# Query, key, gate and value projections as 2x2x2 block products with seven products in place of eight

## The chip, the core and the metric

The kernel runs on one core of a Trainium2 chip. The metric is the device time of one launch in microseconds. TensorE (PE) multiplies, VectorE (DVE) and ScalarE (ACT) work elementwise and read PSUM, GpSimd (POOL) works elementwise in SBUF and issues indirect DMAs, SyncE (SP) issues the other DMAs.

## The reference, cut to what matters

Per token (64 x 32 tokens of width 512): a 32x32 mixing matrix chosen by condition, then linear attention with 32 heads of 128 in blocks of 32, gated and normalised, then a feed-forward part with low-rank additions and a last linear layer with binarised weights. All of it is float32.

```python
qkv = jax.nn.silu(hidden_states @ qkv_w.T)          # q, k, v per head
...
scores = jnp.einsum('bhnd,bhmd->bhnm', cq, ck) * diag_decay
intra = jnp.einsum('bhnm,bhmd->bhnd', scores, cv)
...
xf = xf * jax.lax.rsqrt(jnp.mean(xf * xf, axis=-1, keepdims=True) + EPS)
gate = jax.nn.sigmoid(hidden_states @ gate_w.T)
...
x = x + _L0_attn_ref(_L0_cond_ref(x, ...), ...)
x = x + _L0_ffn_ref(_L0_cond2_ref(x, ...), ...)
```

A sequence has 32 tokens, one block, so no state is carried and only the inner part of the attention is computed.

## The kernel before

Every float32 matmul is made of three passes over operands that are split in a high and a low part (`three`, lines 227 to 231): high by high, high by low, low by high. Activations lie as `hx_hi` and `hx_lo`, 128 partitions by 4 blocks of the width by 2048 tokens, and stay for the whole attention. Weights come head by head into `raw`; ACT copies them to `w_hi` (line 684) and DVE subtracts to get `w_lo` (line 874).

The attention stage runs over 128 units, 32 heads by 4 chunks of 512 tokens, in a loop whose body is two heads. In a unit, PE makes the query, key and gate projections (4 blocks x 3 passes = 12 matmuls of 512 columns each into one PSUM bank), the scores, the product with the values (`attend`, line 439) of the unit before, and four output projections of the unit before (`project_out`, 3 passes each). The value projection of two heads is made in the even head's units with 256 columns a matmul (48 of them). ACT turns each finished bank into `qt`, `kt`, `vt`, `tg`, and squares the attended value; DVE masks the scores, multiplies by the gate (line 923), splits the result (`go_hi`, `go_lo`), and adds each output projection into `acc` (line 937), and the squares into `sq_acc` (line 932). POOL only loads a mask per head (line 310). The order on each engine is the order of the code; engines are held together by counting semaphores.

After the attention come a transition (norm, the residual, ranks of the low-rank parts, and the split of the new activations, on POOL at line 348) and 44 feed-forward units.

## Time and profile before

| | |
|---|---|
| median of 3 runs | 2596.49 us (2594.88 to 2597.59) |
| profiled execution | 2596.92 us, span 2595.2 us |
| PE busy | 2567.3 us, 99% of the span |
| DVE, ACT, POOL busy | 48%, 25%, 7% |
| granted TensorE clock | 0.999 |

Busy time of PE counts from a matmul's issue to its modelled end, and the next one is issued long before that. The start column of the timeline tells the pace. DMA moves 36 GB/s in the mean.

### The profile page before, as it was taken

To read this page: it belongs to the slowest core of one execution; us is meant where nothing else is said; L and a number is where in the kernel's file an instruction comes from. 1 tells how busy PE (TensorE), PEld (TensorE's weight loads), DVE (VectorE), ACT (ScalarE), POOL (GpSimd) and SP (SyncE) were. 2 spreads that over 40 slices of the span, in tenths; PEclk is the share of its full clock that TensorE was granted. 3 is DMA by queue.
4 is the path that set the end of the run, shared out by engine and by line. 5 is a ranking of instruction groups with operands and counts; after the bars stand their busy time and mean duration, and the time that the engine had idled before them with its cause. 6 is when DMAs were issued, how large, how long until landed. Compare 5 with 4: busy or idle time off the path is not lost.

```text
span 2595.2 us, 41665 instructions
## 1 busy us (share of the span) xinstructions
PE 2567.3 (99%) x17320; PEld 2159.6 (83%) x17320; DVE 1238.1 (48%) x1870; ACT 643.6 (25%) x1105; POOL 182.1 (7%) x185
## 2 busy tenths in 40 slices
PE   7999999999999999999999999999999999999998
PEld 7888888888888888888888888888888788888887
DVE  4434343434343534343444444343435865555558
ACT  3222222222222222222222222222222422222223
POOL 4000000000000000000000000000000631111111
PEclk9999999999999999999999999999999999999999
DMA  3000000001010001010000010000002221212122
GB/s 129 18 26 18 26 22 26 18 26 30 14 30 18 26 18 31 13 31 18 26 18 27 18 30 18 26 18 26 22 6 82 86 80 56 57 54 58 50 68 73
DMA packets 39482, 93.53 MB, mean 36 GB/s; under 512 B 6320, under 2 KB 6704, under 8 KB 38192
## 3 DMA queue, kind: packets, MB, share of 16 engines
q1 hardware_dynamic: 30384, 65.37, 8.2%
q0 software_dynamic: 8960, 25.98, 3.5%
q8 instruction: 128, 2.10, 0.3%
q14 instruction: 10, 0.08, 0.0%
HBM read 87.13 MB, written 4.19 MB: 35 GB/s over the span
## 4 chain that ended last, share of the span: by engine, by line
PE 96%; DVE 3%; issue 0%; DMA 0%; ACT 0%; POOL 0%; SPq 0%; ACTq 0%; DVEq 0%
PE bank L229 30%; PE bank L231 29%; PE bank L230 29%; PE bank L439 4%; PE bank L491 2%; PE bank L414 1%; DVE acc L997 1%; PE bank L559 0%; PE bank L644 0%; DVE res L1138 0%; DVE td L1098 0%; DVE acc L990 0%; DVE res L1136 0%; DVE acc L937 0%; DVE sq_acc L985 0%
## 5 line engine op out<-in xcount | busy, mean ns | idle before, releaser
L229 PE MATMUL bank<-hx_hi,w_hi 128*128 128x512 f32 x1536 | 615.3, 401 | 0.0
L231 PE MATMUL bank<-hx_hi,w_lo 128*128 128x512 f32 x1536 | 608.2, 396 | 0.0
L230 PE MATMUL bank<-hx_lo,w_hi 128*128 128x512 f32 x1536 | 608.1, 396 | 0.0
L937 DVE TENSOR_TENSOR acc<-acc,bank 128x512 f32<-128x512 f32 x512 | 351.9, 688 | 472.3 <-PE bank L231 469.7
L923 DVE SCALAR_TENSOR_TENSOR t<-tg,bank 128x512 f32<-128x512 f32 x128 | 88.0, 688 | 646.0 <-ACT sq L707 646.0
L231 PEld LDWEIGHTS bank<-hx_hi,w_lo 128*128 128x128 f32 x1536 | 289.2, 188 | 70.7
L230 PEld LDWEIGHTS bank<-hx_lo,w_hi 128*128 128x128 f32 x1536 | 289.5, 188 | 62.1 <-issue 0.5
L229 PEld LDWEIGHTS bank<-hx_hi,w_hi 128*128 128x128 f32 x1536 | 289.1, 188 | 61.5 <-issue 0.5
L229 PE MATMUL bank<-v_hi,hx_hi 128*128 128x256 f32 x1024 | 294.4, 288 | 1.5 <-DVE hx_lo L894 1.5
L231 PE MATMUL bank<-v_hi,hx_lo 128*128 128x256 f32 x1024 | 288.9, 282 | 0.0
L230 PE MATMUL bank<-v_lo,hx_hi 128*128 128x256 f32 x1024 | 288.0, 281 | 0.0
L229 PE MATMUL bank<-go_hi,w_hi 128*128 128x512 f32 x512 | 216.0, 422 | 0.3 <-DVE acc L937 0.3
L230 PE MATMUL bank<-go_lo,w_hi 128*128 128x512 f32 x512 | 202.0, 394 | 0.0
L231 PE MATMUL bank<-go_hi,w_lo 128*128 128x512 f32 x512 | 201.8, 394 | 0.0
L714 ACT ACTIVATE qt<-bank 128x512 f32<-128x512 f32 x128 | 76.4, 597 | 500.0 <-PE bank L231 500.0
L229 PEld LDWEIGHTS bank<-v_hi,hx_hi 128*128 128x128 f32 x1024 | 193.0, 188 | 4.5 <-DVE hx_lo L894 1.7
L230 PEld LDWEIGHTS bank<-v_lo,hx_hi 128*128 128x128 f32 x1024 | 193.9, 189 | 2.8
L231 PEld LDWEIGHTS bank<-v_hi,hx_lo 128*128 128x128 f32 x1024 | 192.1, 188 | 0.0
L701 ACT ACTIVATE vt<-bank 128x512 f32<-128x512 f32 x128 | 76.5, 598 | 464.6 <-PE bank L231 464.6
L310 POOL DMA_DIRECT2D mb<-misc_dram x32 | 17.2, 538 | 1837.2 <-DVE go_lo L929 1837.2
L730 ACT ACTIVATE tg<-bank 128x512 f32<-128x512 f32 x128 | 76.5, 598 | 280.0 <-PE bank L231 280.0
L229 PE MATMUL bank<-hx_hi,fw_hi 128*128 128x512 f32 x352 | 143.4, 407 | 2.3 <-DVE fw_lo L1046 2.1
(123 smaller groups left out, 3512.0 us busy)
## 6 DMA issues: line engine op xcount, KB each, us to landing
raw<-head_w_dram SPq DMA_DIRECT2D x128, 256.0 KB, 2.7
fraw<-ffn_w_dram SPq DMA_DIRECT2D x33, 256.0 KB, 2.7
raw_v<-v_w_dram SPq DMA_DIRECT2D x16, 512.0 KB, 4.1
acc<-x_tok_dram SPq DMA_DIRECT2D x4, 1024.0 KB, 8.7
out_dram<-res SPq DMA_DIRECT2D x16, 256.0 KB, 2.0
lt<-x_t_dram SPq DMA_DIRECT2D x3, 1024.0 KB, 7.6
mb<-misc_dram POOLq DMA_DIRECT2D x32, 64.5 KB, 2.1
lraw<-b_w_dram,fidx POOLq DMA_INDIRECT x88, 3.0
```

The source lines that it names most:

```text
L229: pe.matmul(dst, w_h, x_h, start=first, stop=False)
L230: pe.matmul(dst, w_h, x_l, start=False, stop=False)
L231: return pe.matmul(dst, w_l, x_h, start=False, stop=last)
L414: mm = pe.matmul(bank_mix(n)[:, col(t)], x_tiles[:, c * TPC + t, col(k)], mixw[:, c * TPC + t, :], start=True, stop=True)
L439: mm = pe.matmul(bank_o[:, col(t)], vt[:, c * TPC + t, col(par)], sm[:, col(t)], start=True, stop=True)
L491: mm = pe.matmul(bank_s[b * SEQ:(b + 1) * SEQ, col(t, SEQ)], kt[:, at], qt[:, at], start=True, stop=True)
L701: act.activation(vt[:, c * TPC + 2 * half:c * TPC + 2 * half + 2, :], bank_v[:, :].rearrange("p (t n) -> p t n", t=2), ACT.Silu).then_inc( ...
L714: act.activation(qt[:, :], bank_q[:, :], ACT.Silu).then_inc(q_sil, 1)
L730: act.activation(tg[:, :], bank_g[:, :], ACT.Tanh, scale=0.5).then_inc(g_tanh, 1)
L923: dve.scalar_tensor_tensor(out=t1[:, :], in0=tg[:, :], scalar=1.0, in1=bank_o[:, :], op0=ALU.add, op1=ALU.mult).then_inc(t1_done, 1)
L937: dve.tensor_tensor(acc[:, n, ck(c)], acc[:, n, ck(c)], bank_out[n % 2][:, :], ALU.add).then_inc(out_acc, 1)
L997: dve.tensor_tensor(at, at, x_c[c], ALU.add).then_inc(x1_done, 1)
```

## The change

Each projection becomes a block product. Two output blocks of 128 (the gates of two heads, or one head's query and key, or for values two pairs of heads) by two chunks of 512 tokens, over two halves of the width, make a 2x2x2 product of blocks, and the scheme needs seven block products, P1 to P7, in place of eight. A product is 2 x 3 matmuls of 512 columns (12 of 256 for values). Tokens go in two halves of 1024, so that the right factors of all seven products (`t_hi`, `t_lo`) lie in SBUF for a half; the mixed activations of the other half are spilled to DRAM and read back, and all weights are loaded and prepared twice.

A *set* is one such projection. Eight sets make one group of four heads: G01, V0, V1, Q0, Q1, G23, Q2, Q3 (gates of two heads, two token quarters of the values of four, query and key of each of four), and there are 128 sets. POOL forms four sums of weight blocks per set in place (`sums`); ACT copies the seven blocks in three pieces of 512, 512 and 768 columns (`left_hi`), DVE subtracts (`left_lo`); the table `LEFT` says in which slot of which earlier set. A set has three PSUM banks of its own roles "a", "b", "c". ACT copies three intermediate results out (`snap_copy`, after P1, P5 and P6), DVE adds a bank and a snap for three of the four results (`join`, after P2, P7 and P3), ACT applies the function (`form`). P6, P7 and P3 wait for snaps, P4 for the second join, P5 and P2 for joins of the set before.

Scores follow P5 and P6, attends P7 and P4 in sets Q1, G23, Q3 and the next G01 (`after`); output projections, now of two heads summed in one PSUM group (two x 3 matmuls), follow the first four products in Q2, Q3 and the next V0 and V1. Squares are summed by POOL (`add_square`), no longer by DVE. The second attend of a head waits for the first step of the gate (`t1_done`) of the first. The transition is made in two stages, the second one behind the first two feed-forward units; the first half's activations are spilled and read back there. PE's code is written out without loops.

```diff
+CPH = NC // 2
+QUADS = HEADS // 4
+SETS = 8 * QUADS
+NSETS = 2 * SETS
+P1, P5, P6, P2, P7, P3, P4 = range(7)
+PLACE = [0, 1, 3, 2, 4, 5, 6]
...
+G01, V0, V1, Q0, Q1, G23, Q2, Q3 = range(8)
...
+LEFT = [[(1, 0, "a"), (1, 1, "b"), (1, 2, "c"), (2, 0, "d"), (2, 1, "e")],
+        [(1, 2, "first")],
+        [(1, 0, "c"), (1, 1, "d")],
+        [(0, 2, "first"), (1, 0, "a"), (1, 1, "b"), (1, 2, "c")]
+        ] + 4 * [[(1, 0, "a"), (1, 1, "b"), (1, 2, "d")]]
...
-            def project(par, part, c, dst, done):
-                for k in range(KH):
-                    mm = three(pe, dst[:, :], w_hi[par][:, part, col(k)], w_lo[par][:, part, col(k)],
-                               hx_hi[:, k, ck(c)], hx_lo[:, k, ck(c)], k == 0, k == KH - 1)
-                mm.then_inc(done, 1)
-
...
+            def sums(w):
+                r = raw[:, w % 2]
+                a11, s1, a12, s2, a21, s4, a22 = (r[:, i, :] for i in range(7))
+                pool.wait_ge(ld_raw[w % 2], 16 * (w // 2) + 16)
+                pool.tensor_tensor(s1, a21, a22, ALU.add).then_inc(s_sum, 1)
+                pool.wait_ge(s_sum, 4 * w + 1)
+                pool.tensor_tensor(a21, a11, a21, ALU.subtract).then_inc(s_sum, 1)
+                pool.tensor_tensor(s2, s1, a11, ALU.subtract).then_inc(s_sum, 1)
+                pool.wait_ge(s_sum, 4 * w + 3)
+                pool.tensor_tensor(s4, a12, s2, ALU.subtract).then_inc(s_sum, 1)
...
+            def product(n, j):
...
+                if j in (P1, P6, P7):
+                    pe.wait_ge(s_lo_done, 3 * (n - pos + 2 if pos in (V0, V1) else n) + GROUP_OF[j] + 1)
+                if j == P1 and n >= 2:
+                    pe.wait_ge(formed, 4 * (n - 2) + 4)
+                if j == P5 and n >= 1:
+                    pe.wait_ge(joined, 3 * (n - 1) + 1)
+                if j == P6:
+                    pe.wait_ge(snapped, 3 * n + 1)
+                if j == P2 and n >= 1:
+                    pe.wait_ge(joined, 3 * (n - 1) + 3)
+                if j == P7:
+                    pe.wait_ge(snapped, 3 * n + 3)
+                if j == P3:
+                    pe.wait_ge(snapped, 3 * n + 2)
+                if j == P4:
+                    pe.wait_ge(joined, 3 * n + 2)
+                opens = j in (P1, P5, P2)
...
+                else:
+                    for k in range(2):
+                        mm = three(pe, dst[:, :], s_hi[:, n % 2, PLACE[j], col(k)],
+                                   s_lo[:, n % 2, PLACE[j], col(k)], t_hi[:, j, k, :], t_lo[:, j, k, :],
+                                   opens and k == 0, k == 1, True)
+                mm.then_inc(p_done, 1)
...
+            def after(n, j):
...
+                if h is not None and j in (P5, P6):
+                    score(h, j - P5)
+                if outs and j < KH:
+                    project_out(*outs, j)
...
+                if h is not None and j in (P7, P4):
+                    attend(h, int(j == P4))
...
+            def left_hi(w, g):
...
+                if w >= 2:
+                    act.wait_ge(p_done, 7 * released_by(w - 2) + GROUP_END[g] + 1)
+                act.activation(s_hi[:, w % 2, GROUPS[g], :], raw[:, w % 2, GROUPS[g], :], ACT.Copy
+                               ).then_inc(s_hi_done, 1)
...
+            def snap_copy(n, i):
...
+                act.activation(snap[:, i, :], bank_of(n, "bcb"[i])[:, :], ACT.Copy).then_inc(snapped, 1)
...
+            def left_lo(w, g):
+                dve.wait_ge(s_hi_done, 3 * w + g + 1)
+                dve.tensor_tensor(s_lo[:, w % 2, GROUPS[g], :], raw[:, w % 2, GROUPS[g], :],
+                                  s_hi[:, w % 2, GROUPS[g], :].bitcast(F32), ALU.subtract
+                                  ).then_inc(s_lo_done, 1)
...
+            def join(n, i):
...
+                j, role, part = [(P2, "a", 0), (P7, "b", 1), (P3, "c", 2)][i]
...
+                dve.tensor_tensor(dst, src, add, ALU.add).then_inc(joined, 1)
```

On ACT, before, one unit (an odd head's second chunk; `sq` is the square):

```order
L714 ACTIVATE qt<-bank 128x512 [waits q_done]
L707 ACTIVATE sq<-bank 128x512 [waits sq_added,o_done]
L684 ACTIVATE w_hi<-raw 128x512 [waits ld_w2]
L726 ACTIVATE kt<-bank 128x512 [waits k_done]
L730 ACTIVATE tg<-bank 128x512 [waits t1_done,g_done]
```
and now a set Q1 (first the snap after P1; `qk` is written by `form`, `s_hi` are weights of the next set):

```order
L961 ACTIVATE snap<-bank 128x512 [waits joined,p_done]
L946 ACTIVATE s_hi<-raw 128x512 [waits p_done,s_sum]
L961 ACTIVATE snap<-bank 128x512 [waits joined,p_done]
L946 ACTIVATE s_hi<-raw 128x512 [waits p_done,s_sum]
L961 ACTIVATE snap<-bank 128x512 [waits joined,p_done]
L976 ACTIVATE qk<-qk 128x512 [waits joined]
L946 ACTIVATE s_hi<-raw 128x768 [waits p_done,s_sum]
L976 ACTIVATE qk<-qk 128x512 [waits joined]
L981 ACTIVATE sq<-bank 128x512 [waits sq_added,o_done]
L976 ACTIVATE qk<-qk 128x512 [waits joined]
L976 ACTIVATE qk<-bank 128x512 [waits p_done]
```
The weight copy of 768 columns stands between the first two forms, and the square behind the second one, ahead of the last two.

On DVE, before, the head of a unit:

```order
L923 SCALAR_TENSOR_TENSOR t<-tg,bank 128x512 [waits sq_done,g_tanh]
L926 TENSOR_SCALAR go_hi<-t,mb 128x512 [waits t1_done]
L929 SCALAR_TENSOR_TENSOR go_lo<-t,mb,go_hi 128x512 [waits goh_done]
L932 TENSOR_TENSOR sq_acc<-sq_acc,sq 128x512
L873 ISA
L874 TENSOR_TENSOR w_lo<-raw,w_hi 128x512 [waits wh_done]
```
and now the set Q1, from its first weight difference (`s_lo`) over the masks (`sm`) and two joins (`qk` from a bank and a snap) to the gate:

```order
L1240 TENSOR_TENSOR s_lo<-raw,s_hi 128x512 [waits s_hi_done]
L1270 TENSOR_TENSOR sm<-bank,mb 128x512 [waits o_done,ld_m0,s_done]
L1240 TENSOR_TENSOR s_lo<-raw,s_hi 128x512 [waits s_hi_done]
L1270 TENSOR_TENSOR sm<-bank,mb 128x512 [waits o_done,ld_m0,s_done]
L1262 TENSOR_TENSOR qk<-bank,snap 128x512 [waits snapped,p_done]
L1240 TENSOR_TENSOR s_lo<-raw,s_hi 128x768 [waits s_hi_done]
L1262 TENSOR_TENSOR qk<-bank,snap 128x512 [waits snapped,p_done]
L1288 SCALAR_TENSOR_TENSOR t<-tg,bank 128x512 [waits go_done,formed,sq_done]
L1300 TENSOR_SCALAR go_hi<-t,mb 128x512 [waits t1_done,out_done]
```
The 768-wide difference stands between the first two joins; the gate, on which the second attend waits, stands behind the second. In a set G01 DVE has, first the gate of the head before:

```order
L1288 SCALAR_TENSOR_TENSOR t<-tg,bank 128x512 [waits go_done,formed,sq_done]
L1300 TENSOR_SCALAR go_hi<-t,mb 128x512 [waits t1_done,out_done]
L1302 SCALAR_TENSOR_TENSOR go_lo<-t,mb,go_hi 128x512 [waits goh_done]
L1240 TENSOR_TENSOR s_lo<-raw,s_hi 128x512 [waits s_hi_done]
L1270 TENSOR_TENSOR sm<-bank,mb 128x512 [waits o_done,ld_m1,s_done]
L1240 TENSOR_TENSOR s_lo<-raw,s_hi 128x512 [waits s_hi_done]
L1246 TENSOR_TENSOR wo_lo<-raw_o,wo_hi 128x1024 [waits wo_hi_done]
L1270 TENSOR_TENSOR sm<-bank,mb 128x512 [waits o_done,ld_m1,s_done]
L1240 TENSOR_TENSOR s_lo<-raw,s_hi 128x768 [waits s_hi_done]
L1262 TENSOR_TENSOR tg<-bank,snap 128x512 [waits snapped,p_done]
L1240 TENSOR_TENSOR s_lo<-raw,s_hi 128x512 [waits s_hi_done]
L1262 TENSOR_TENSOR tg<-bank,snap 128x512 [waits snapped,p_done]
```
Two more weight differences and that of the output weights (`wo_lo`) have come ahead of the gate.

On POOL the loop of the attention stage held, before, only loads of masks:

```order
L318 ISA
L310 ISA [waits go_done]
L310 DMA mb<-misc_dram 128x129
L310 ISA [waits go_done]
L310 DMA mb<-misc_dram 128x129
L318 REGISTER_ALU
L318 COMPARE_AND_BRANCH
```
and now, for each set, the four sums (`raw`, 128x256 each) and in the mean one square to add:

```order
L490 TENSOR_TENSOR sq_acc<-sq_acc,sq 128x512 [waits sq_added,sq_done] x2
L474 TENSOR_TENSOR raw<-raw 128x256 [waits ld_raw1]
L476 TENSOR_TENSOR raw<-raw 128x256 [waits s_sum]
L477 TENSOR_TENSOR raw<-raw 128x256
L479 TENSOR_TENSOR raw<-raw 128x256 [waits s_sum]
L490 TENSOR_TENSOR sq_acc<-sq_acc,sq 128x512 [waits sq_added,sq_done] x2
```
Four to six two-input instructions per set stand where POOL had none; the mask loads have gone to SP.

## Rows read from the trace of the kernel before

**Rows 1.** The page: busy time by engine, and granted clock in 40 slices

```profile
PE 2567.3 (99%) x17320; PEld 2159.6 (83%) x17320; DVE 1238.1 (48%) x1870; ACT 643.6 (25%) x1105; POOL 182.1 (7%) x185
...
PEclk9999999999999999999999999999999999999999
```
**Rows 2.** The page: chain that ended last, shares by engine

```profile
PE 96%; DVE 3%; issue 0%; DMA 0%; ACT 0%; POOL 0%; SPq 0%; ACTq 0%; DVEq 0%
```
**Rows 3.** Groups by line and shape, PE: names, count, busy us, mean ns, idle

```profile
L229 PE MATMUL bank<-hx_hi,w_hi 128*128 128x512 f32 x1536 | 615.3, 401 | 0.0
...
L229 PE MATMUL bank<-v_hi,hx_hi 128*128 128x256 f32 x1024 | 294.4, 288 | 1.5 <-DVE hx_lo L894 1.5
...
L229 PE MATMUL bank<-go_hi,w_hi 128*128 128x512 f32 x512 | 216.0, 422 | 0.3 <-DVE acc L937 0.3
```
**Rows 4.** Timeline of one steady unit: start us, duration us, engine, line, names

```profile
1000.60 1.05 PE L439 MATMUL bank<-sm,vt 128*128 128x128 f32 x8
...
1000.80 0.60 ACT L714 ACTIVATE qt<-bank 128x512 f32<-128x512 f32 x1 [5.59 <-PE bank L231]
...
1002.20 0.39 PE L229 MATMUL bank<-hx_hi,w_hi 128*128 128x512 f32 x1
...
1002.40 0.69 DVE L923 SCALAR_TENSOR_TENSOR t<-tg,bank 128x512 f32<-128x512 f32 x1 [3.73 <-ACT sq L707]
...
1004.32 0.68 DVE L932 TENSOR_TENSOR sq_acc<-sq_acc,sq 128x512 f32<-128x512 f32 x1
...
1006.88 0.40 PE L231 MATMUL bank<-hx_hi,w_lo 128*128 128x512 f32 x1
...
1013.31 1.05 PE L439 MATMUL bank<-sm,vt 128*128 128x128 f32 x8
```
**Rows 5.** Timeline of the start

```profile
11.58 6.59 PE L414 MATMUL bank<-mixw,acc 128*128 128x128 f32 x32 [11.58 <-DVE mixw L889]
...
19.65 0.39 PE L229 MATMUL bank<-v_hi,hx_hi 128*128 128x256 f32 x1 [1.48 <-DVE hx_lo L894]
...
20.11 0.28 PE L229 MATMUL bank<-v_hi,hx_hi 128*128 128x256 f32 x1
...
22.14 0.29 PE L231 MATMUL bank<-v_hi,hx_lo 128*128 128x256 f32 x1
...
34.02 0.46 PE L491 MATMUL bank<-qt,kt 128*32 128x32 f32 x32
```
**Rows 6.** Groups by line and shape, other engines

```profile
L937 DVE TENSOR_TENSOR acc<-acc,bank 128x512 f32<-128x512 f32 x512 | 351.9, 688 | 472.3 <-PE bank L231 469.7
...
L874 DVE TENSOR_TENSOR w_lo<-raw,w_hi 128x512 fp32r<-128x512 f32 x128 | 87.3, 684 | 0.0
...
L684 ACT ACTIVATE w_hi<-raw 128x512 fp32r<-128x512 f32 x128 | 79.3, 622 | 0.3 <-DMA raw<-head_w_dram 0.3
...
L1032 DVE TENSOR_TENSOR rk_lo<-lt,rk_hi 128x1024 fp32r<-128x1024 f32 x4 | 4.8, 1223 | 3.0 <-ACT rk_hi L791 3.0
...
L791 ACT ACTIVATE rk_hi<-lt 128x1024 fp32r<-128x1024 f32 x4 | 4.1, 1053 | 0.0
```
**Rows 7.** Timeline where DVE and POOL meet, in the transition and near the end

```profile
2019.42 1.28 DVE L937 TENSOR_TENSOR acc<-acc,bank 128x512 f32<-128x512 f32 x2
...
2064.05 5.00 DVE L1046 TENSOR_TENSOR fw_lo<-fraw,fw_hi 128x512 fp32r<-128x512 f32 x1
...
2017.41 6.53 POOL L348 TENSOR_TENSOR hx_lo<-acc,hx_hi 128x2048 fp32r<-128x2048 f32 x1 [29.27 <-ACT hx_hi L752]
...
2063.62 4.88 POOL L348 TENSOR_TENSOR hx_lo<-acc,hx_hi 128x2048 fp32r<-128x2048 f32 x1
...
2543.94 6.03 DVE L1098 TENSOR_TENSOR td<-td,const 128x512 f32<-128x512 f32 x1
...
2544.46 4.95 POOL L399 TENSOR_TENSOR rk_lo<-acc,rk_hi 128x512 fp32r<-128x512 f32 x4
```
**Rows 8.** Windows: busy us (count) of PE, PEld, DVE, ACT, POOL in the transition

```profile
1980.00:2080.00 100.00, 93.98 (x558) 76.45 (x548) 81.08 (x75) 40.44 (x55) 47.49 (x24) 1.00 0.33 113
```

More of the change, by code:

```diff
@@ L35 @@
 TPC = NT // P
-BPC = NT // SEQ
 HEADS, D = 32, 128
@@ L42 @@
 HD = HEADS * D
-UNITS = HEADS * NC
 FUNITS = FC * NC
-Q, K, G, O = range(4)
 GB = P // RANK
@@ new lines, in score @@
+            def score(h, c):
+                u = 2 * h + c
+                pe.wait_ge(formed, 4 * qk_set(h) + 4)
+                wait(pe, masked, u)
+                for t in range(TPC):
+                    for b in range(P // SEQ):
+                        at = slice(t * P + b * SEQ, t * P + (b + 1) * SEQ)
+                        mm = pe.matmul(bank_s[b * SEQ:(b + 1) * SEQ, col(t, SEQ)], qk[:, 1, c, at],
+                                       qk[:, 0, c, at], start=True, stop=True)
+                mm.then_inc(s_done, 1)
@@ L498, in _ @@
-            mix(0)
-            pe.wait_ge(mix_lo, KH)
-            unit(0, 0)
-            for c in range(1, NC):
-                mix(c)
-            pe.wait_ge(mix_lo, 2 * KH)
-            unit(0, 1, mixing=True)
-            for i in range(HEADS // 2 - 1):
-                for j in range(2, 10):
-                    unit(i, j)
-            def sum_squares(c):
-                pe.wait_ge(sq_added, LAST + c + 1)
-                wait(pe, ms_done, c)
-                pe.matmul(bank_v[:, :], ones[:, :], sq_acc[:, ck(c)], start=True, stop=True
-                          ).then_inc(ss_done, 1)
@@ new lines, in tail @@
+            def tail(half):
+                last = HEADS * (half + 1) - 1
+                pair = last // 2
+                n = SETS * (half + 1)
+                project_out(pair - 1, 1, 0)
+                project_out(pair - 1, 1, 1)
+                score(last, 0)
+                project_out(pair - 1, 1, 2)
+                score(last, 1)
+                project_out(pair - 1, 1, 3)
+                attend(last, 0)
+                if half == 0:
+                    product(n, P1)
+                else:
+                    transpose_a(0)
+                attend(last, 1)
+                if half == 0:
+                    product(n, P5)
+                for k in range(KH):
+                    project_out(pair, 0, k)
+                if half == 1:
+                    transpose_a(1)
+                    sum_squares(2, bank_s)
+                    rank(0)
+                for k in range(KH):
+                    project_out(pair, 1, k)
+                if half == 1:
+                    sum_squares(3, bank_o)
+                    for g in range(1, 4):
+                        if g < 3:
+                            transpose_a(g + 1)
+                        rank(g)
@@ new lines, in one_set @@
+            def one_set(n):
+                h, before = head_at(n), head_at(n - 1) if n % SETS else None
+                if before is not None:
+                    square(2 * before + 1)
+                prepare(n, "first")
+                if n != SETS:
+                    snap_copy(n, 0)
+                    mixed_out(n, 0)
+                    prepare(n, "a")
+                    snap_copy(n, 1)
+                else:
+                    for j in (P6, P2, P7, P3, P4):
+                        right_hi(1, j)
+                    prepare(n, "a")
+                mixed_out(n, 1)
+                prepare(n, "b")
+                if n % 8 == Q0:
+                    out_hi(n // 8 * 2)
+                if n % 8 == G01 and n % SETS:
+                    out_hi(n // 8 * 2 - 1)
+                snap_copy(n, 2)
+                mixed_out(n, 2)
+                prepare(n, "c")
+                if n == SETS - 1:
+                    right_hi(1, P1)
+                form(n, 0)
+                mixed_out(n, 3)
+                prepare(n, "d")
+                form(n, 1)
+                prepare(n, "e")
+                if h is not None:
+                    square(2 * h)
+                form(n, 2)
+                form(n, 3)
@@ L1077, in funit @@
                                   ).then_inc(fal_done, 1)
+            for k in range(KH):
+                add_out(PAIRS - 1, 0, k)
+            mean(2, bank_s)
+            mask_ranks(0)
+            for k in range(KH):
+                add_out(PAIRS - 1, 1, k)
+            mask_ranks(1)
+            mean(3, bank_o)
+            mask_ranks(2)
+            mask_ranks(3)
             ranks_lo(0)
```

1274 lines of the change are left out of this document (781 added, 493 removed).

## Prediction

> **What bounds the kernel now.** I read the busy table first, then the granted clock by slices, then the chain of work that ended last. TensorE (PE) is busy 99% of the span at full clock, VectorE (DVE) 48%, ScalarE (ACT) 25%, GpSimd (POOL) 7% [rows 1]; the chain is PE for 96% of it [rows 2]. So the kernel is as long as its PE instruction stream, and each matmul taken out is worth one issue interval, not one "mean ns": matmuls overlap, so the 401 ns of the grouped rows [rows 3] count twice. The interval comes from the timeline of a steady unit. Between the rows at 1002.20 and 1006.88 lie 20 issues of 128x512 matmuls: 4.68/20 = 0.234 us [rows 4]. Seventeen issues of the value projection's 128x256 matmuls take 2.03 us, 0.119 us each [rows 5]. A whole unit without values, from one attend to the next, is 12.71 us [rows 4]; 48 x 0.234 = 11.23 of it is three-pass matmuls, so score and attend cost 1.48 together (I use 0.58 and 0.90).
>
> **What the change takes off PE.** The query, key and gate projections are three groups (one per pass) of 1536 matmuls [rows 3], 4608; after, 96 sets x 7 products x 2 k x 3 passes = 4032. That is 576 x 0.234 = 134.8 us. Values are three groups of 1024 [rows 3], 3072; after, 32 sets x 84 = 2688: 384 x 0.119 = 45.9 us. The output projection keeps its 1536 matmuls (two heads now share a PSUM group, which halves DVE's adds, not PE's work). Score, attend, mixing and the whole feed-forward part keep their counts. **Gain if PE never waits: 180.7 us.** Eight sets, one group of four heads over 1024 tokens, then hold 6 x 42 x 0.234 + 2 x 84 x 0.119 + 96 x 0.234 + 8 x 1.48 = 113.3 us of PE; there are 16 such groups.
>
> **Busy sums of the other engines are no bound.** Per eight sets, with 0.60 to 0.62 a 512-wide ACT pass, 0.69 a DVE one, 1.05 and 1.22 for 1024 columns [rows 4, 6] and 0.84 and 0.95 in between for 768 (estimates from these): ACT has 24 snaps, 32 forms, 8 squares, 16 + 8 weight copies and two output-weight copies, 57 us; DVE has 24 weight differences, 24 joins, 16 adds, 8 masks, 8 gates of 1.92 (1002.40 to 1004.32 [rows 4]) and two output-weight differences, 69 us; POOL has 32 sums, which no row shows (four 512-wide subtractions in a row take 4.95 [rows 7], 1.24 each, so between 0.62 and 1.24; I take 0.7, nearer to the half since the work is by column), and 8 squares of 1.24, 32 us. All are under 113. Before, each result of PE had most of a unit in which to be used. Now P6, P7, P3 and P4 of a set wait for copies and sums of the same set's earlier products.
>
> **The chain inside a set.** A reader of a finished product starts 0.20 us after PE has issued the next work (attend at 1000.60, ACT at 1000.80 [rows 4]). Let P2 start at 0 in a set that carries a head but no output projections (the second query-key set, Q1, and the second gate set, G23; the order rows are of Q1). P2 is seen at 1.60; first join 0.69, first form 0.60, 768-wide weight copy 0.84 (it stands behind that form on ACT), its difference 0.95 (it stands ahead of the second join on DVE), second join 0.69: 5.37. PE wants P4 after P2, P7, attend and P3, at 3 x 1.40 + 0.90 = 5.10, so it waits 0.3. Then second form 0.60, square 0.60, gate value 0.69 give 7.26 for the second attend, which PE wants at 5.4 + 1.4 = 6.8: another 0.5. **0.8 us in Q1; about 1.0 in G23**, which inherits ACT's lag (the square behind the last form).
> In the first gate set (G01) DVE is the late one. The square of the head before ends some 2.1 us into the set; then DVE has, in order, a gate 1.92, difference 0.65, mask 0.65, difference 0.65, output-weight difference 1.2, mask 0.65, difference 0.95, join 0.69, a wait of 1.2 for form and copy, difference 0.65, join 0.69: 12.0. PE wants P4 at 6 x 1.40 + 2 x 0.58 + 0.90 = 10.5: 1.5 late, and the second attend 1.1 more. **2.6 us.** In the first query-key set (Q0) the 1.05 us output-weight copy stands ahead of the third snap: P7 and P4 lose **0.4**. The other four sets have four output projections of 1.40 between their products, which cover the same chains. Sum 4.8 us per group of eight, x 16 = **77 us**.
>
> **POOL against DVE.** The sums put a long row of two-input POOL instructions beside DVE for the first time. The trace has such meetings: a DVE difference of the form that takes 0.68 elsewhere [rows 6] took 5.00 when it began 0.4 us behind a POOL subtraction of 4.88, and a DVE product took 6.03 beside four POOL subtractions in a row of 4.95; DVE adds that read PSUM kept 1.28 for two beside a 6.53 us POOL one [rows 7]. So differences (two SBUF inputs) are held, joins, adds and masks are not. In G01 the square's add and the four sums start together with DVE's gate: three or four DVE instructions are held there, in Q0 one, in Q1 and G23 half of one each. At 0.7 a meeting that is 1.8 + 0.7 + 0.4 + 0.4 = 3.3 us a group, 53 us in all; the bound below is 0 (DVE comes first), the bound above is rival C. I take half, **27 us**, because some held work has slack (masks are wanted late) and either engine may come first.
> The Trainium skill ("SBUF — State Buffer", Who interferes with whom) says that a DVE instruction with two SBUF inputs and a GpSimd instruction that reads SBUF exclude each other, the later one blocked until the first finishes. The 5.00 agrees; by that wording a meeting costs one POOL instruction, and the sum below would end at most 26 us higher, at 2570. The 6.03 shows more than the wording, a wait through four instructions, and the row decides.
>
> **The three seams.** Start: PE now mixes two chunks first, and seven right factors of 1024 columns are summed (4 x 1.22 on DVE), copied (1.05) and split (7 x 1.22), largely in turn. From the first mixing at 11.6 [rows 5] I get P1 at 19, P4 at 39 and the second set at 41.5, of which 8 mixes (twelve take 10.9 [rows 5], so 7.3) and 9.8 are work: 24.4 idle against 13.1 now (first projection at 19.65 less 6.6 of mixing [rows 5]). **+11.** Middle: the same factors again, under 11.2 us of output projections, with eight adds between them on DVE; the outputs and P4 of the first set of the second half wait **9** by the same durations. End: the transition now has 6.0 us of PE idle in 100 [rows 8]; loading the accumulator back and the two-stage ranks: **+4** (0 to 15, no row shows the reload).
>
> **Sum**, against the profiled execution's 2596.92 (0.43 above the median of the runs): 2596.9 - 180.7 + 77 + 27 + 24 = **2544 us**, 2.0% faster.
>
> **Rivals.**
> B, the waits are hidden: ACT and DVE overlap consecutive instructions better than my row by row sum, and only the seams and some 30 us of waits stay: 2597 - 181 + 54 = 2470. For it: my chain misses PE's wish by 0.3 to 0.5 us in places, a few tens of ns a hop; against: G01's list alone is over by 1.5.
> C, slower: a held DVE instruction waits for the whole run of sums, as the 6.03 row shows, in G01 (1.24 + 2.8) and in Q0 (2.8): 6.8 x 16 = 109 us on top of the 77, 2597 - 181 + 77 + 109 + 24 = 2626. It decides from 157 us of waits in all, 9.8 a group of eight. For it: the row; against: each sum after a semaphore wait opens a gap in which DVE can slip in, and the four of the row had none.
> D, the change doesn't do what it says: the interval is set by something other than the count (open PSUM groups that change banks every six matmuls, PE code without loops), so that PE stays at its old length: 2597 or above. Against: passes change bank within a unit now without a longer interval [rows 4].
>
> **Chances.** Forecast 0.55 (2500 to 2600), B 0.19, C 0.18, D 0.08. About 0.2% is what a measurement of this kernel can tell from no change. Faster: nearly all of the forecast and B, 0.73; within: the edge of the forecast and of D, 0.06; slower: C and the rest of D, 0.21. The range goes from B's time to C's, with the tails beyond them left out: 2470 to 2630.
>
> **What would show it.** PE matmuls fewer by 960 and the interval still 0.234 and 0.119: if not, D. PE idle between 77 and 130 us over the attention stage, most of it ahead of P4 (released by the second join), ahead of attend (by the gate's first step), most in every eighth set. DVE differences with a mean well over 0.68 and single ones of 1.4 and more beside POOL sums: over 1 us more on the mean, C; none, B. A first set ending near 41 us. The forecast fails if PE waits for weights (sums or their load come late), which I hold covered by two sets of lead, or if forms lag so far that scores wait.

## The result: slower by 1%, where 2% faster was forecast

| | before | after |
|---|---|---|
| median, beside each other on one chip | 2596.52 us (4 runs) | 2621.34 us (4 runs) |
| ratio, 95% interval | | 1.0095 [1.0077, 1.0112] |
| profiled execution | 2596.92 us, span 2595.2 | 2619.25 us, span 2617.4 |
| mean granted clock | 0.999 | 0.980 |

The page of after: busy time by engine, granted clock in 40 slices, chain of work that ended last (they answer to [rows 1, 2]).

```profile
PE 2438.4 (93%) x16360; PEld 2025.6 (77%) x16360; DVE 1570.6 (60%) x2140; ACT 1038.2 (40%) x1759; POOL 785.6 (30%) x789
...
PEclk9999999999999999999999999999999899999999
...
PE 68%; DVE 16%; issue 10%; ACT 6%; DMA 0%; DVEq 0%; POOL 0%; ACTq 0%; SPq 0%
```

The 960 matmuls are gone, 17320 to 16360, and PE's share of the chain has fallen from 96% to 68%: PE now waits. DVE is busy for 60% of the span, which by itself looks harmless. Where PE waits is in the list of waits of after (engine, line, awaited work: us in total, times, longest).

```profile
PE bank L665 <- DVE sm L1270: 71.8, 31, 2.4
PE bank L677 <- DVE t L1288: 31.9, 49, 3.2
```

The first row is the second score of a head, which waits for the first mask: 31 times (in the 14 G01 sets that carry a head, in the 16 G23 sets and in one Q1 set), 2.3 us each in the mean. The second is the second attend, which waits for the gate's first step. Joins hardly show.

One G01 set in the timeline (start, duration, engine, line; in brackets the idle time before and what ended it). It begins at 1404.15 and ends at 1421.71.

```profile
1406.71 0.69 DVE L1288 SCALAR_TENSOR_TENSOR t<-tg,bank 128x512 f32<-128x512 f32 x1 [1.67 <-ACT sq L981]
...
1406.76 1.29 POOL L490 TENSOR_TENSOR sq_acc<-sq_acc,sq 128x512 f32<-128x512 f32 x1 [3.39 <-ACT sq L981]
...
1407.06 0.46 PE L665 MATMUL bank<-qk 128*32 128x32 f32 x32
...
1407.51 0.83 DVE L1300 TENSOR_SCALAR go_hi<-t,mb 128x512 fp32r<-128x512 f32 x1
...
1408.01 0.92 POOL L474 TENSOR_TENSOR raw<-raw 128x256 f32<-128x256 f32 x1
...
1408.37 1.11 DVE L1302 SCALAR_TENSOR_TENSOR go_lo<-t,mb,go_hi 128x512 fp32r<-128x512 f32 x1
...
1409.01 1.06 POOL L476 TENSOR_TENSOR raw<-raw 128x256 f32<-128x256 f32 x1
...
1409.40 1.21 DVE L1240 TENSOR_TENSOR s_lo<-raw,s_hi 128x512 fp32r<-128x512 f32 x1
...
1410.03 1.17 POOL L477 TENSOR_TENSOR raw<-raw 128x256 f32<-128x256 f32 x1
...
1410.54 0.68 DVE L1270 TENSOR_TENSOR sm<-bank,mb 128x512 f32<-128x512 f32 x1
1411.14 0.68 DVE L1240 TENSOR_TENSOR s_lo<-raw,s_hi 128x512 fp32r<-128x512 f32 x1
1411.28 1.13 POOL L479 TENSOR_TENSOR raw<-raw 128x256 f32<-128x256 f32 x1
...
1411.36 0.46 PE L665 MATMUL bank<-qk 128*32 128x32 f32 x32 [2.25 <-DVE sm L1270]
1411.73 1.75 DVE L1246 TENSOR_TENSOR wo_lo<-raw_o,wo_hi 128x1024 fp32r<-128x1024 f32 x1
...
1412.31 0.41 PE L350 MATMUL bank<-t_hi,s_lo 128*128 128x512 f32 x1
...
1412.94 0.63 PE L349 MATMUL bank<-t_lo,s_hi 128*128 128x512 f32 x1
```

Read DVE from top to bottom: gate, its two output parts, a weight difference, the first mask. The first scores are there at 1407.52, but the mask starts at 1410.54, behind the work that stands ahead of it in the code, and PE, with the second scores due, stands for 2.25 us. Then PE's matmuls slow down: that of 1412.31 takes 0.41 us, that of 1412.94 takes 0.63. The windows show why (us; busy us and count of PE, PEld, DVE, ACT, POOL; granted clock, DMA share, GB/s).

```profile
1397.00:1404.00 7.00, 7.00 (x39) 6.02 (x38) 4.76 (x7) 2.48 (x4) 1.29 (x1) 1.00 0.22 75
1412.55:1415.95 3.40, 3.40 (x10) 2.62 (x9) 3.00 (x4) 0.36 (x1) 0.00 (x0) 0.50 0.43 125
```

After the wait the granted clock is 0.50, 1.2 GHz, and before it 1.00, 2.4 GHz. That happens in all 14 G01 sets that carry a head and in 5 of the 16 G23 sets; in the other 11 G23 sets the clock stays at 1.00 behind a wait that is as long.

**The account.** PE's instructions come in a known order, so each product, score and attend can be given its time from its own start to the next one's, less 0.2335 us a 512-column matmul, 0.1194 a 256-column one, 0.48 a score and 0.90 an attend. What is left over is waiting, or slow clock. Means over the 13 groups of eight sets away from the seams, us; values within 0.1 are the account's noise.

| kernel | G01: first snap (P6) | first mask (2nd score) | second join (P4) | gate (2nd attend) | other, mostly half clock | G01 in all | G23 | Q1 | V0 |
|---|---|---|---|---|---|---|---|---|---|
| after | -0.1 | 2.5 | 0.1 | 1.0 | 1.6 | 5.0 | 4.0 | 1.0 | 0.6 |
| second score bank | -0.1 | 0.2 | 3.6 | 1.3 | 0.7 | 5.7 | 2.6 | 1.0 | 0.9 |
| first mask early | -0.1 | 0.2 | 3.7 | 1.3 | 0.4 | 5.6 | 3.5 | 1.0 | 0.4 |
| no sums | -0.1 | 1.6 | 0.8 | 1.3 | 0.0 | 3.6 | 2.8 | 1.0 | 0.0 |
| late pieces | 1.3 | 3.2 | 0.1 | 0.0 | 1.4 | 6.0 | 4.6 | -0.1 | 0.4 |
| bank + late pieces | 1.3 | 0.2 | 0.1 | 0.4 | 0.1 | 2.1 | 0.6 | -0.1 | 0.9 |
| the same, outputs placed | 0.4 | 0.2 | 0.1 | 0.1 | -0.1 | 0.7 | 0.5 | -0.1 | 0.2 |

The other four sets of a group (V1, Q0, Q2, Q3) are within 0.3 of their issue time in every one. So after waits 5.0 + 4.0 + 1.0 + 0.6, less 0.2 in the others, 10.4 us a group; 136 over the 13 groups, and at the same rate (the first gate set of each half carries no head) 21 in the other three, 157 in all. From 180.7 saved and a span longer by 22.2 there remain 22.2 + 180.7 - 157 = 46 us for the seams. (This takes the attention of before at the account's intervals as well. Its trace lies some 17 us above them, so the seams may cost up to 63.)

### The profile page after: what moved, and what is told of

Its sections match the earlier page's. It is cut to its first block, busy times and chain, and to the rows that moved or that the text cites. A ratio compares the mean times of both kernels' runs of the same rounds, so it can differ in the third digit from the quotient of the medians.

```text
span 2617.4 us, 41354 instructions
## 1 busy us (share of the span) xinstructions
PE 2438.4 (93%) x16360; PEld 2025.6 (77%) x16360; DVE 1570.6 (60%) x2140; ACT 1038.2 (40%) x1759; POOL 785.6 (30%) x789
## 4 chain that ended last, share of the span: by engine, by line
PE 68%; DVE 16%; issue 10%; ACT 6%; DMA 0%; DVEq 0%; POOL 0%; ACTq 0%; SPq 0%
PE bank L348 21%; PE bank L350 20%; PE bank L349 20%; DVE t L1288 3%; DVE go_hi L1300 2%; DVE qk L1262 2%; ACT s_hi L946 2%; DVE s_lo L1240 2%; ACT sq L981 2%; PE bank L677 2%; PE bank L665 1%; DVE tg L1262 1%; PE bank L781 1%; DVE sm L1270 1%; DVE go_lo L1302 1%
## 5 line engine op out<-in xcount | busy, mean ns | idle before, releaser
L348 PE MATMUL bank<-t_hi,s_hi 128*128 128x512 f32 x1344 | 567.1, 422 | 23.8 <-DVE tg L1262 6.2
L349 PE MATMUL bank<-t_lo,s_hi 128*128 128x512 f32 x1344 | 539.0, 401 | 0.0
L350 PE MATMUL bank<-t_hi,s_lo 128*128 128x512 f32 x1344 | 538.7, 401 | 0.0
L1240 DVE TENSOR_TENSOR s_lo<-raw,s_hi 128x512 fp32r<-128x512 f32 (+1 forms) x384 | 333.7, 870 | 211.1 <-ACT s_hi L946 209.3
L348 PEld LDWEIGHTS bank<-t_hi,s_hi 128*128 128x128 f32 x1344 | 260.8, 194 | 104.0 <-issue 16.4
L350 PEld LDWEIGHTS bank<-t_hi,s_lo 128*128 128x128 f32 x1344 | 260.3, 194 | 59.0
L349 PEld LDWEIGHTS bank<-t_lo,s_hi 128*128 128x128 f32 x1344 | 261.8, 195 | 46.1
L946 ACT ACTIVATE s_hi<-raw 128x512 fp32r<-128x512 f32 (+1 forms) x384 | 267.7, 698 | 0.0
L348 PE MATMUL bank<-s_hi,t_hi 128*128 128x256 f32 x896 | 255.8, 285 | 3.3 <-ACT snap L961 1.7
L349 PE MATMUL bank<-s_lo,t_hi 128*128 128x256 f32 x896 | 253.5, 283 | 0.0
```

Source lines behind the costliest of these rows:

```text
L348: pe.matmul(dst, w_h, x_h, start=first, stop=False, skip_group_check=open_bank)
L349: pe.matmul(dst, w_h, x_l, start=False, stop=False, skip_group_check=open_bank)
L350: return pe.matmul(dst, w_l, x_h, start=False, stop=last, skip_group_check=open_bank)
L946: act.activation(s_hi[:, w % 2, GROUPS[g], :], raw[:, w % 2, GROUPS[g], :], ACT.Copy).then_inc(s_hi_done, 1)
L1240: dve.tensor_tensor(s_lo[:, w % 2, GROUPS[g], :], raw[:, w % 2, GROUPS[g], :], s_hi[:, w % 2, GROUPS[g], :].bitcast(F32), ALU.subtract).th ...
```

## The experiments

Theory A: in G01 and G23 DVE's list of work is longer than PE's set, and PE meets that at whichever of its waits comes first. Theory B: the single score bank and the mask's place behind other work are the cause by themselves. Theory C: POOL's sums hold DVE, and that sets the time. Later runs add theory E: each edit only moves the wait, which turns up at a third place. A question beside them is what the half clock costs.

### A bank of its own for the second score

`own` is true for the second chunk in G01, Q1 and G23; the bank is one of the output projections', free there.

```diff
-                wait(pe, masked, u)
+                if own:
+                    free_bank(h)
+                else:
+                    wait(pe, masked, u)
...
-                        mm = pe.matmul(bank_s[b * SEQ:(b + 1) * SEQ, col(t, SEQ)], qk[:, 1, c, at],
+                        mm = pe.matmul(bank[b * SEQ:(b + 1) * SEQ, col(t, SEQ)], qk[:, 1, c, at],
```

> One edit: in G01, Q1 and G23 sets the second chunk's scores go into a bank of the output projections that is free there, so TensorE no longer waits for the first mask before them. The trace of after books 2.5 us a set in G01 and 2.6 in G23 to that wait, about 82 us over 16 groups of eight sets, and some 31 us more to the half clock behind it. Theory A (VectorE's list of work in these sets is too long, TensorE meets it at whichever wait comes first): the waits turn up again at the first attend, the join before P4 and the gate before the second attend; only 30 to 55 us are gained, 2566 to 2591. Theory B (the single score bank is the cause by itself): all of it goes, about 110 us, 2510. Theory C (VectorE held by GpSimd's sums sets the time): no change, 2615 to 2625.

Measured: 2608.06 us, ratio to before 1.0044 [1.0027, 1.0060]. Some 13 us came back, far less than even theory A had set down. The timeline of this kernel, the same G01 set:

```profile
1417.83 0.68 DVE L1277 TENSOR_TENSOR tg<-bank,snap 128x512 f32<-128x512 f32 x1
...
1418.56 0.80 PE L348 MATMUL bank<-t_hi,s_hi 128*128 128x512 f32 x1 [3.39 <-DVE tg L1277]
```

PE now stands 3.39 us ahead of P4 for the second join, and its list of waits has turned over: no row of `sm`, and instead

```profile
PE bank L348 <- DVE tg L1277: 79.2, 32, 5.7
```

The set has become 17.80 us long, from 17.56. The wait has moved, as A says; B, with 2510, has fallen. A's size was wrong: a G01 set lost 0.7 us, and what was gained is G23's alone (4.0 to 2.6 us a set).

### The first mask early in DVE's order

`early` is true in G01 and G23; the gate's three steps are divided so that its output parts come behind the mask.

```diff
-                if before is not None:
+                early = before is not None and h is not None
+                if early:
+                    gate_value(2 * before + 1)
+                    mask(2 * h)
+                    gate_parts(2 * before + 1)
+                elif before is not None:
                     gate(2 * before + 1)
                 prepare(n, "first")
                 added(n, 0)
                 prepare(n, "a")
-                if h is not None:
+                if h is not None and not early:
                     mask(2 * h)
```

> VectorE's order alone: in G01 and G23 the first mask goes ahead of the two output parts of the head before and ahead of the first weight difference; nothing else moves. Theory A: the wait for the first mask goes (2.5 and 2.6 us a set), and as much as with the second score bank turns up before P4, since the list has the same length: 2600 to 2612. Theory B (the mask's place in the order and the single bank are the cause): 80 to 115 us gained, 2505 to 2540.

Measured: 2614.62 us, 1.0071 [1.0054, 1.0087], 2.6 us beyond A's range and 75 from B's. The mask is on time, and 3.7 us stand before P4. This is the same wait reached by another edit: the list has the same length, only its order differs.

### Late pieces: less in the list of G01

```diff
-LEFT = [[(1, 0, "a"), (1, 1, "b"), (1, 2, "c"), (2, 0, "d"), (2, 1, "e")],
-        [(1, 2, "first")],
+LEFT = [[(1, 0, "a"), (2, 0, "b")],
+        [(0, 1, "first"), (1, 1, "first"), (0, 2, "a"), (1, 2, "b")],
...
-        [(0, 2, "first"), (1, 0, "a"), (1, 1, "b"), (1, 2, "c")]
-        ] + 4 * [[(1, 0, "a"), (1, 1, "b"), (1, 2, "d")]]
+        [(0, 2, "first"), (1, 0, "a"), (1, 1, "b"), (1, 2, "f")]
+        ] + 4 * [[(1, 0, "a"), (1, 1, "b"), (1, 2, "f")]]
...
-                if n % 8 == G01 and n % SETS:
-                    out_lo(n // 8 * 2 - 1)
...
+                if n % 8 == Q3 and (n + 1) % SETS:
+                    out_lo(n // 8 * 2 + 1)
```

(Slot "f" stands behind the gate on DVE and behind the square on ACT. With it, the counts of finished copies and differences become one semaphore for each piece, since the order of the pieces is no longer the same everywhere, and `out_hi` moves as `out_lo` does.)

> The weight differences and roundings for the two sets behind G01 are spread: G01 keeps two of its five pieces, V0 takes four, the third piece of a head set goes behind that set's gate, and the conversion of the odd pair's output weights moves from G01 to the end of Q3. The score bank stays single. Theory A: VectorE has 4.1 us less to do in a G01 set ahead of its last join and 1.0 less ahead of the join in Q1 and G23, so the waits at P4 and at the second attend go (36 and 12 us) and part of the wait for the first mask stays, since the gate of the head before still stands ahead of the mask: 50 to 100 us gained, 2520 to 2570. Theory B: only the waits behind the score go, 10 to 30 us gained, 2590 to 2610. Theory C: no change, 2615 to 2625.

Measured: 2615.73 us, 1.0073 [1.0057, 1.0090], all but no gain, and a miss for A as written. The time lies in C's range, 2615 to 2625, but not because nothing changed. The second join and the gate are now on time in G01, G23 and Q1, just as A has it (0.1 us or less, from 1.0 in Q1). (Of the waits set down, the 36 us are the second attend's and the 12 those of P4: 2.4 and 0.8 us a group by the account.) But the mask is no earlier, and in G01 the wait for it grew to 3.2 us: ScalarE makes the output weights' rounding (1.05 us) ahead of the square that starts the gate, and DVE their difference (1.23 us) ahead of the gate. The rounding also stands ahead of the first snap of G01, so that P6 now waits 1.3 us for that snap (in the second row below). And the granted clock falls in every G23 set too, where PE waits 0.4 us for the first snap and 2.7 for the mask. PE's waits:

```profile
PE bank L667 <- DVE sm L1274: 83.2, 32, 3.2
PE bank L349 <- ACT snap L963: 31.6, 31, 2.9
```

### Both together

The second score bank and the late pieces in one kernel, with the first mask where after has it.

> The second score bank and the late pieces together. Each alone gave 13 and 5 us because the wait moved: with the second bank it stands before P4 (3.6 us in G01, 1.8 in G23), with the late pieces before the second score (3.2 and 2.7). Theory A (VectorE has more to do between these points than TensorE's set is long): with both exits closed the list fits, G01 keeps about 1 us a set, G23 0.5, Q1 none, of 10 us a group some 8 go: 2480 to 2510. Theory E (each edit only moves the wait, and it turns up at a third place, the first attend or the next set's P1): 2590 to 2610. Theory C: 2600 to 2610.

Measured: 2506.87 us, 0.9659 [0.9643, 0.9675], inside A's range and far below those of E and C (from 2590 and 2600 up). Edits worth 13 and 6 us alone, by the ratios, are worth 113 together. The G01 set of the same place is 14.61 us long, by the windows:

```profile
1328.73:1343.34 14.61, 12.99 (x125) 10.07 (x124) 11.01 (x16) 6.88 (x12) 7.34 (x6) 1.00 0.25 83
```

DVE's busy time there is 11.01 us, in after 13.17, and the granted clock 1.00. PE's own issue in such a set is 12.6 us by the account's intervals (7 products, 2 scores, 2 attends): in after DVE has more to do than that, here less.

### The early mask with the late pieces

The diffs of the early mask and of the late pieces in one kernel.

> Late pieces and the early first mask, with the single score bank of the kernel after. Theory A: as with the second bank and late pieces, 2480 to 2510: the mask then ends before the second score is due and the joins come on time. Theory B: like the early mask alone, at most 20 us better than that. Theory E: 2590 to 2610.

Measured: 2520.44 us, 0.9705 [0.9689, 0.9721], 10 us above A's range, far below B's (some 2595). The single score bank can stay if the mask comes first and the list fits. 2.7 us a G01 set are left, against 2.1 with the second bank. So neither theory is enough alone. The list has to fit, since the early mask alone gave little. And what PE wants early may not stand late in it: with the late pieces alone DVE is busy for 11.81 us of a G01 set, less than PE's 12.6, and PE still stood 3.2 us for the mask.

### Without POOL's sums

```diff
-                if n + 2 < NSETS:
-                    sums(n + 2)
...
+                sp.dma_start(raw[:, w % 2, 1:6:2, :], set_w[w % SETS][:, 0:3, :]).then_inc(ld_raw[w % 2], 16)
...
-                act.wait_ge(s_sum, 4 * w + [1, 3, 4][g])
+                act.wait_ge(ld_raw[w % 2], 32 * (w // 2) + 32)
```

> GpSimd's four sums of weight blocks a set are left out; the three blocks of sums are filled by a second load of the same weights, so the output is not the reference's. VectorE's differences should fall back to their undisturbed length (684 ns for 512 columns, 487 for the gate's first part, 751 for its second), about 0.84 us a set or 108 us of VectorE time. Theory C (the hold sets the time): 60 to 110 us gained, 2510 to 2560. Theory A (the length of VectorE's list, of which holds are a part, in G01 and G23 some 1 to 2 us a set): 25 to 60 us, 2560 to 2595, and the waits for the first mask shrink by about 1 us but stay. Theory B: within 10 us, since one bank still serializes the two scores.

Measured: 2566.81 us, 0.9891 [0.9874, 0.9907], 53 us less than after by the ratios. DVE's groups of after (line, operation, shape, count, busy us, mean ns, idle before), whole run:

```profile
L1240 DVE TENSOR_TENSOR s_lo<-raw,s_hi 128x512 fp32r<-128x512 f32 x256 | 202.8, 793 | 126.7 <-ACT s_hi L946 126.6
...
L1240 DVE TENSOR_TENSOR s_lo<-raw,s_hi 128x768 fp32r<-128x768 f32 x128 | 131.1, 1024 | 84.4 <-ACT s_hi L946 82.7
...
L1302 DVE SCALAR_TENSOR_TENSOR go_lo<-t,mb,go_hi 128x512 fp32r<-128x512 f32 x128 | 117.4, 917 | 4.5
L1300 DVE TENSOR_SCALAR go_hi<-t,mb 128x512 fp32r<-128x512 f32 x128 | 101.5, 793 | 13.5
...
L1246 DVE TENSOR_TENSOR wo_lo<-raw_o,wo_hi 128x1024 fp32r<-128x1024 f32 x32 | 48.7, 1521 | 3.9 <-ACT wo_hi L954 3.9
```

and without the sums:

```profile
L1226 DVE TENSOR_TENSOR s_lo<-raw,s_hi 128x512 fp32r<-128x512 f32 x256 | 175.5, 686 | 124.6 <-ACT s_hi L932 124.1
...
L1226 DVE TENSOR_TENSOR s_lo<-raw,s_hi 128x768 fp32r<-128x768 f32 x128 | 122.3, 955 | 84.5 <-ACT s_hi L932 82.7
...
L1286 DVE TENSOR_SCALAR go_hi<-t,mb 128x512 fp32r<-128x512 f32 x128 | 100.9, 788 | 13.5
L1288 DVE SCALAR_TENSOR_TENSOR go_lo<-t,mb,go_hi 128x512 fp32r<-128x512 f32 x128 | 96.1, 751 | 4.5
...
L1232 DVE TENSOR_TENSOR wo_lo<-raw_o,wo_hi 128x1024 fp32r<-128x1024 f32 x32 | 41.2, 1288 | 4.0 <-ACT wo_hi L940 4.0
```

The sums cost DVE 27.3 + 8.8 + 21.3 us in the first three of these groups and 7.5 in the output weights' differences, 65 in all. Its list is shorter by that, the wait for the mask falls from 2.5 to 1.6 us and stays, and the half clock is gone from the G01 sets. One of them, by the windows:

```profile
1367.79:1383.91 16.12, 13.17 (x125) 10.08 (x124) 11.73 (x18) 8.57 (x15) 2.58 (x2) 1.00 0.32 106
```

That is theory A with the holds as part of the list; the time lies in A's range, 7 us short of C's.

And the same edit on top of the second bank and the late pieces:

> The run before (second score bank, late pieces) without GpSimd's sums; the blocks of sums are filled by a second load, so the output is not the reference's. Theory A: once VectorE's list fits its sets, its holds are covered, and leaving the sums out is worth 0 to 20 us against the run with both. Theory C (a hold costs its own time wherever the list stands): the 54 us of the run without sums alone come again, 2430 to 2460.

Measured: 2483.30 us, 0.9568 [0.9552, 0.9584], 24 us less than with the sums: close above A's 0 to 20 and less than half of C's 54, the gain that it had alone. A hold has no price of its own. It costs what the list it stands in makes of it.

### What the half clock costs

Twice, once with after's order and once with late pieces, unused matmuls fill the wait:

```diff
+                if h is not None and j == P6 and n % 8 in (G01, G23):
+                    free_bank(h)
+                    for _ in range(16):
+                        pe.matmul(bank_x0[:, 0:2 * P], t_hi[:, P6, 0, 0:P], t_hi[:, P6, 1, 0:2 * P],
+                                  start=True, stop=True)
```

> Sixteen extra matmuls of 256 columns, which compute nothing that is used, go ahead of the second scores in G01 and G23 sets, 1.8 us in the shadow of the wait there. Theory A and B alike: no wait is shorter by it. If the half granted clock that is seen behind this wait follows from TensorE's standing still, the clock stays up and 25 to 31 us come back, 2590 to 2597. If the low clock has another cause, or costs nothing on the path, the time stays: 2617 to 2626; where the wait is shorter than 1.8 us the extra matmuls cost up to 5 us.

Measured: 2613.80 us, 1.0074 [1.0057, 1.0091], 5 to 8 us less than after, not 25 to 31, and hardly more than the intervals can tell. The clock does stay up. The G01 set of after, by the windows:

```profile
1404.15:1421.71 17.56, 14.49 (x125) 11.29 (x124) 13.17 (x18) 8.57 (x15) 6.78 (x6) 0.90 0.23 69
```

and of this kernel:

```profile
1403.36:1420.93 17.57, 15.07 (x141) 12.13 (x140) 13.17 (x18) 8.59 (x15) 6.79 (x6) 1.00 0.21 69
```

Clock 0.90 and 1.00, DVE 13.17 and 13.17, length 17.56 and 17.57. With the clock up PE reaches the join's wait sooner and stands there 1.2 us longer (1.3, from 0.1), and 0.3 longer ahead of the second attend. The half clock, to which the account books 1.6 us of each G01 set, lies beside DVE's list.

> Late pieces with the single score bank, and the sixteen unused matmuls ahead of the second score in G01 and G23. With after's own order the fill kept the clock up and gave 7 us, because the joins came no sooner. With late pieces nothing waits behind the stretch of half clock, which is 6.8 us a group in that trace, 3.4 us lost. If the half clock costs its own length once nothing behind it waits (theory A's reading): 45 to 55 us gained on late pieces alone, 2560 to 2571. If it costs nothing on the path: 2610 to 2616.

Measured: 2563.71 us, 0.9871 [0.9854, 0.9887], 52 us less than late pieces alone. A G01 and a G23 set of late pieces alone, by the windows:

```profile
1403.79:1422.39 18.60, 14.28 (x126) 11.39 (x124) 11.81 (x17) 6.91 (x12) 7.31 (x6) 0.91 0.20 65
1353.35:1370.53 17.18, 14.29 (x126) 11.39 (x124) 10.84 (x16) 6.70 (x12) 6.63 (x6) 0.90 0.10 32
```

and with the fill:

```profile
1365.72:1382.75 17.03, 14.58 (x141) 12.29 (x140) 11.82 (x17) 6.92 (x12) 7.36 (x6) 1.00 0.21 71
1317.29:1332.45 15.16, 14.57 (x141) 12.29 (x140) 10.41 (x16) 6.70 (x12) 6.64 (x6) 1.00 0.13 36
```

The set behind the wait no longer ends on DVE's list, and so what the slow stretch adds to the matmuls is lost: the two pairs of sets differ by 1.57 us and 2.02, and 14 G01 sets with a head and 16 G23 sets make 54 of it. Of the 2.02 some 0.4 is not the clock: the wait for the mask is shorter there (2.2 us, from 2.7), since `go_lo` is not held (0.75 us in the mean, 1.13 with the late pieces alone). This also says why late pieces alone gained nothing: what the list gave back, the longer waits and the clock took.

### A version that beats both

```diff
                 snap_copy(n, 2)
+                if n % 8 == G01 and n % SETS:
+                    out_hi(n // 8 * 2 - 1)
...
                 join(n, 1)
+                if n % 8 == G01 and n % SETS:
+                    out_lo(n // 8 * 2 - 1)
...
+                if n % 8 == V0:
+                    prepare(n, "first")
```

(On top of the second bank and the late pieces, whose lines at Q3's end go; in V0 the pieces now stand between the gate's first step and its output parts.)

> The version with the second score bank and the late pieces, with three more moves that its trace asks for: the rounding of the odd pair's output weights from Q3's end to G01 behind the third snapshot (ScalarE stands in front of the first snapshot with it, 1.3 us a set before P6), its difference from ahead of G01's mask to behind the second join, and in V0 the two first differences ahead of the output parts (P6 waits 0.8 us for them). Theory A: of the 2.1 us that G01 and the 0.9 that V0 still wait, 2 to 2.6 go, 32 to 42 us: 2465 to 2475. Theory E (the wait turns up before P4 or the first attend instead): within 10 us of 2507.

Measured: 2476.43 us, 0.9539 [0.9524, 0.9555], 4.6% faster than before, 1 us above A's range, far below E's (within 10 us of 2507), and 120 us below the kernel before. The page (busy times, chain):

```profile
PE 2388.2 (97%) x16360; PEld 2009.6 (81%) x16360; DVE 1543.1 (62%) x2140; ACT 1028.7 (42%) x1759; POOL 753.0 (30%) x789
...
PE 81%; DVE 9%; issue 5%; ACT 4%; DMA 0%; POOL 0%; ACTq 0%; DVEq 0%; SPq 0%
```

and the same G01 set, by the windows:

```profile
1308.24:1321.48 13.24, 12.82 (x126) 10.14 (x124) 11.23 (x16) 6.88 (x12) 6.63 (x6) 1.00 0.18 58
```

The same matmuls as in after and all but the same work on DVE (1543 us of it against 1571): 145 us lie in where DVE's and ScalarE's work stands, and in one PSUM bank.

## Why the prediction was wrong, step by step

**The gain on PE: right.** 960 matmuls fewer, and the four sets without waits run at the interval of 0.234 and 0.119 us. The 180.7 us are there, and rival D (the change doesn't do what it says) is out. The last version shows 120 of them as a result.

**The chain inside a set: right where it was drawn, and one wait was not drawn.** Q1 was put at 0.8 us and measures 1.0, in the places named, ahead of P4 (0.3) and of the second attend (0.7). G23's same two places were put at 1.0 and measure 0.4 + 0.7, the second attend in G01 at 1.1 and measures 1.0, Q0 at 0.4 and measures 0.2. The failed step is the list of G01, and the words "about 1.0 in G23". The list ran from gate to last join and was held against P4 and the second attend alone. It had the first mask in it, ending 2.1 + 1.92 + 0.65 + 0.65 = 5.3 us into the set by its own durations, and the second scores, which wait for that mask, are due after three products and a score, 3 x 1.40 + 0.58 = 4.8. It was not held against them because, in the prediction's words, "masks are wanted late". The wait of the `score` function on `masked` stood in the code before as after; before, a unit's other work covered it. It costs 2.5 and 2.6 us a set, where these durations alone would give 0.5. The rest is that the list runs late and slowly. In the G01 set above the gate starts 2.6 us into the set in place of 2.1, `go_hi` takes 0.83 us, `go_lo` 1.11 and the difference 1.21, and the mask ends at 7.1. In the kernel before the gate's two output parts took less, and a difference 0.68 [rows 6]:

```profile
L929 DVE SCALAR_TENSOR_TENSOR go_lo<-t,mb,go_hi 128x512 fp32r<-128x512 f32 x128 | 96.1, 751 | 4.6
...
L926 DVE TENSOR_SCALAR go_hi<-t,mb 128x512 fp32r<-128x512 f32 x128 | 62.3, 487 | 4.5
```

So holds make 1.2 of the 1.8 us by which the mask is later; without the sums the wait is shorter by 0.9. In exchange the 1.5 us ahead of P4 in G01 are not seen: once PE has stood for the mask, the join is on time. Summed, the four costed sets wait 10.2 us a group where 4.8 and 1.7 for the holds were put.

**POOL against DVE: the mechanism right, the half taken wrong, the whole in part luck.** The prediction worked out 3.3 us a group, 53 us, and took half because some held work has slack. The trace gives 65 us of DVE time, and leaving out the sums gives 53 us of the kernel's. That the two 53 agree is luck: by the account G01 gains 1.4 us a set, G23 1.2, V0 0.6 and Q0 and Q1 nothing, where the prediction had put 1.8, 0.4, nothing, 0.7 and 0.4. There was no slack in G01 and G23, where DVE's list is the bound. With the list mended it is 24, about the half. A meeting costs 0.3 to 0.6 us, where 0.7 was put: the difference of 1409.40 and `go_lo` of 1408.37 end 0.54 and 0.55 us behind the end of the sum that they met, `wo_lo` 1.07 behind its own.

**Rival C: the time nearly right by luck, the mechanism wrong.** It gave 2626 by a hold through the whole run of sums. In the timeline above the difference of 1409.40 waits for the sum of 1409.01, which ends at 1410.07, and ends itself at 1410.61, while the next sum still runs to 1411.20. The longest weight difference of the run took 1.51 us (768 columns; 1.24 for 512), not 3 or more. C's ground against itself was the gap ahead of a sum that waits for a semaphore. That is not what let this difference in: the sum of 1410.03 waits for none. What decides the order was not tried. The 157 us of waits from which C was to decide were reached, but by the mask.

**The half clock: not in the prediction at all.** The mean granted clock of before was 0.999, and no step asked what a wait does to it. In after it turned out to cost only 5 to 8 us, because DVE is late anyway; in the late-pieces kernel 52.

**The seams: 46 us or more in place of 24,** by the balance above; this was not tried by an experiment. The start is the largest piece. The timeline of after:

```profile
16.68 8.93 PE L616 MATMUL bank<-mixw,acc 128*128 128x128 f32 x64 [16.68 <-DVE mixw L1218]
25.36 0.47 PE L348 MATMUL bank<-t_hi,s_hi 128*128 128x512 f32 x1
...
51.08 0.39 PE L348 MATMUL bank<-s_hi,t_hi 128*128 128x256 f32 x1 [0.52 <-DVE s_lo L1240]
```

P1 was put at 19 and comes at 25.36, since the mixing itself starts 5 us later than before [rows 5]; the second set was put at 41.5 and starts at 51.08. That makes 21 us in place of 11. The middle waits some 16 us in place of 9 up to the end of the first set of the second half, and the sets V1, Q0 and Q1 behind it wait another 11 that the prediction had not drawn. Behind the last attend the span lasts 20 us longer than before, and 8 of these are output projections that stood ahead of it before: 12 in place of 4.

**Rival B** (waits hidden, 2470) is what the last version reaches by moving work, not what this code does.

## What to carry to other kernels

An engine that is busy 60% of the span can be the bound in two sets of eight: write its list out for the set and hold every wait of the fast engine against it, those that the change doesn't touch too. When one edit removes the largest wait and gains nothing, look where the wait went before the theory is dropped: here edits worth 13 and 6 us made 113 together. A price, of a port or of a slow clock, is only a price where nothing later ends the stretch: the slow clock cost 5 to 8 us in one order and 52 in another.

## What the runs showed of the hardware that was not expected

**The clock falls behind waits of a tuned steady stage.** Behind waits of about 2.5 us the granted clock went to 0.50 for 3.4 us in every G01 set of after that carries a head. Behind waits of 2.6 us it did so in 5 of 16 G23 sets only, so the length of the wait alone does not decide it. Behind waits of 1.6 to 1.8 us (no sums) it stayed at 1.00, and with unused matmuls in the long wait as well. So it takes the standing still, and something more that no run here shows.

**A DVE instruction with one wide SBUF input is held as well.** `go_hi`, a TENSOR_SCALAR, took 487 ns before, when POOL had no work beside it; in after 793, and 788 without the sums, so the sums are not the cause. It meets the addition of the square: without the sums 120 of the 128 overlap one and take 0.81 us in the mean, and the 8 that meet nothing on POOL take 0.48. In the G01 set above, POOL's addition ends at 1408.05 and `go_hi` at 1408.34, 0.29 us behind it. The gate's step on a PSUM bank (`t`, 0.69) ran beside the same addition unhindered. The Trainium skill ("SBUF — State Buffer", Who interferes with whom) counts `tensor_scalar` among the operations that can take the port pair shared with GpSimd and so exclude it; the trace agrees, with 0.79 us in place of 0.49. The prediction had named the two-input operations alone.

**A sum of 256 columns on POOL** took 0.89 to 1.00 us in the mean, where 0.7 was put between 0.62 and 1.24; where no DVE instruction ran beside them, single ones took 0.74.
